# Small-head attention stages of a four-layer decoder: projections inside the block, one stacked operand for four heads

## The diff under test

The projection block is gone; its matmuls open the attention block. One-hot matmuls (`expand`) place high and low parts of each head's q and k in a group of 32 rows: 24 rows of data, two for the maximum, six empty. Both operands of all 8 units are made before the first unit. A head's scores are a matmul over its own rows of the stack: 24 rows for the maxima, 26 for the exponentials. Maxima are computed and reduced in pairs of banks (four banks in all), and the scores have two banks where they had three. The maxima are added to the query stack by matmuls into a bank, and ScalarE copies all of it. In layer 2 a second projection with swapped weight columns gives the rotated partner; in layer 3 the rotation is folded into the weights. The constants are loaded in parts, units go by batch first, and clearing of some tiles moves to GpSimd beside a norm. Cut to its core:

```diff
+    head, dim = row % 32 // DH, row % DH
+    col = np.arange(P)[None, :]
+    for name, blocks in (("q_hi_rows", (0, 2)), ("q_lo_rows", (1,)), ("k_hi_rows", (0, 1)), ("k_lo_rows", (2,))):
+        put(name, sum((col == 32 * head + DH * i + dim).astype(np.float32) for i in blocks))
+    put("one_rows", (row % 32 == 24) | (row % 32 == 25))
...
+    def attention_stage(source, w_qkv, bq, bk, bv, turned=False, folded=False, causal=False, guard=False):
...
+        units = [(b, g) for b in range(B) for g in range(4)]
...
+        MX, ST, PVB, MISC = (0, 2), (4, 5), 6, 7
+        PAIR_AT = {14: 0, 15: 1, 1: 2, 3: 3, 5: 4, 7: 5, 9: 6, 11: 7}
+        COPY, RESULT, FLUSH, ROWS = 2, 5, 9, 13
...
+        rows_of = ((turners[:, 0, :], turners[:, 1, :]), (turners[:, 2, :], turners[:, 3, :]))
...
+        def stacked(u, n):
+            if n == 1:
+                return k_all[:, u, :]
+            tile, at = (sel_flat, u) if u < 4 else ((gate_parts, u - 4) if u < 6 else (x_lo, u - 6))
+            return tile[:, at * S:(at + 1) * S]
+
+        PROJ_BANK = {(0, 0): 0, (0, 1): 1, (0, 2): 2, (0, 3): 3, (1, 0): 6, (1, 1): 7, (1, 2): 2, (1, 3): 3}
+        V_BANK = (4, 5)
+        if turned:
+            order = [(0, 0), (0, 2), (0, 1), (0, 3), (0, "v"), (1, "v"), (1, 0), (1, 2), (1, 1), (1, 3)]
+        else:
+            order = [(0, 0), (0, 1), (0, "v"), (1, "v"), (1, 0), (1, 1)]
+        number = {k: i + 1 for i, k in enumerate(order)}
...
+                def project(b, n):
+                    if n in (2, 3) and b == 1:
+                        pe.wait_ge(*proj_used.at(number[0, n]))
+                    x = source[:, tok(b)]
+                    if n == "v":
+                        for q in range(QT):
+                            ins = pe.matmul(bank_of(b, n)[:, q * P:(q + 1) * P], x[:, q * P:(q + 1) * P], wv,
+                                            start=True, stop=True)
+                    else:
+                        w = (wq, wk, rope_w[:, 0, :], rope_w[:, 1, :])[n]
+                        ins = pe.matmul(bank_of(b, n), w, x, start=True, stop=True)
+                    ins.then_inc(*proj.up())
+
+                def expand(u, n):
+                    b, g = units[u]
+                    e = 2 * u + n
+                    r = slice(32 * g, 32 * g + 32)
+                    pe.wait_ge(*lo_done.at(2 * b + n + 1))
+                    if e >= 2:
+                        pe.wait_ge(*ex_used.at(e - 1))
+                    else:
+                        pe.wait_ge(*proj_used.at(number[e, "v"]))
+                    to = bank[:, ST[e % 2], :]
+                    pe.matmul(to, rows_of[n][0][r, :], his[n][r, tok(b)], start=True, stop=False)
+                    pe.matmul(to, rows_of[n][1][r, :], los[n][r, tok(b)], start=False, stop=True
+                              ).then_inc(*ex_done.up())
+
+                def max_pair(u, i):
+                    q, jj = divmod(i, 2)
+                    n = u * NP + i
+                    if i == 0:
+                        pe.wait_ge(*ex_used.at(2 * u + 2))
+                    if n >= 2:
+                        pe.wait_ge(*mx_used.at(n - 1))
+                    elif turned:
+                        pe.wait_ge(*proj_used.at(len(order)))
                     keys = (q + 1) * P if causal else S
...
+                    for a in range(2):
+                        j = 2 * jj + a
+                        r = slice(32 * j, 32 * j + 24)
+                        to = bank[:, MX[n % 2] + a, :]
+                        ins = pe.matmul(to[:, 0:keys], stacked(u, 0)[r, q * P:(q + 1) * P], stacked(u, 1)[r, 0:keys],
+                                        start=True, stop=True)
...
+                        for a in range(2):
+                            to = bank[:, MX[n % 2] + a, :]
+                            ins = pe.matmul(to[:, q * P:(q + 1) * P], identb[:, :], causal_s[:, :], start=False,
+                                            stop=True, skip_group_check=True)
                     ins.then_inc(*mx_done.up())
...
+                def place_maxima(u):
+
...
+                    pe.matmul(bank[:, MISC, :], ident_r, stacked(u, 0), start=True, stop=False,
+                              skip_group_check=True)
                     for q in range(QT):
-                        ins = pe.transpose(bank[0:8, MISC, q * P:(q + 1) * P], max_parts[:, q, :].bitcast(F32), ident)
+                        ins = pe.matmul(bank[:, MISC, q * P:(q + 1) * P], max_flat[:, q, :], ident_r, start=False,
+                                        stop=True, skip_group_check=True)
...
-                    if m >= NS:
-                        pe.wait_ge(*exp_done.at(m - NS + 1))
+                    if m >= 2:
+                        pe.wait_ge(*exp_done.at(m - 1))
                     lo = kt * P if causal else 0
-                    st = bank[:, ST_BANKS[m % NS], :]
-                    ins = pe.matmul(st[:, lo:S], key_op(u, j)[:, kt * P:(kt + 1) * P], query_op(u, j)[:, lo:S],
+                    r = slice(32 * j, 32 * j + 26)
+                    st = bank[:, ST[m % 2], :]
+                    ins = pe.matmul(st[:, lo:S], stacked(u, 1)[r, kt * P:(kt + 1) * P], QM[r, u % 2, lo:S],
                                     start=True, stop=True)
...
+                for b, n in order:
+                    project(b, n)
+                    if (b, n) == (1, "v"):
+                        for n in range(2):
+                            expand(0, n)
+                for i in range(NP):
+                    max_pair(0, i)
+                    if i + 1 < NU:
+                        for n in range(2):
+                            expand(i + 1, n)
+                place_maxima(0)
                 for u in range(NU):
...
+                        if n in PAIR_AT and u + 1 + (n >= 14) < NU:
+                            max_pair(u + 1 + (n >= 14), PAIR_AT[n])
...
+                def rotate(b, n):
+                    f = feats[n][:, tok(b)]
+                    tmp = y_feat[:, tok(b)]
+                    dve.wait_ge(*proj.at(number[b, n]))
+                    dve.tensor_tensor(f, bank_of(b, n), K("l2_cos"), ALU.mult).then_inc(*proj_used.up())
+                    dve.wait_ge(*proj.at(number[b, n + 2]))
+                    step(dve.tensor_tensor(tmp, bank_of(b, n + 2), K("l2_sin"), ALU.mult))
+                    dve.sem_inc(*proj_used.up())
+                    step(dve.tensor_tensor(f, f, tmp, ALU.add))
+                    dve.sem_inc(*turned_done.up())
+
...
+                def reduce_pair(u, i):
+                    q, jj = divmod(i, 2)
+                    n = u * NP + i
...
+                    dve.tensor_reduce(neg_max[:, q, 2 * jj:2 * jj + 2], bank[:, MX[n % 2]:MX[n % 2] + 2, 0:keys],
+                                      X_AXIS, ALU.max, negate=True).then_inc(*mx_used.up())
...
+                    hi, lo = max_rows[:, :, :, 24], max_rows[:, :, :, 25]
+                    step(dve.tensor_copy(hi, neg_max[:, :, :]))
+                    dve.tensor_tensor(lo, neg_max[:, :, :], hi.bitcast(F32), ALU.subtract).then_inc(*mp_done.up())
...
+                def copy_rows(u, n):
+                    e = 2 * u + n
+                    act.wait_ge(*ex_done.at(e + 1))
+                    if n == 0:
+                        act.copy(stacked(u, 0), bank[:, ST[e % 2], :]).then_inc(*ex_used.up())
+                    else:
+                        act.activation(stacked(u, 1), bank[:, ST[e % 2], :], ACT.Identity, bias=K("one_rows")
+                                       ).then_inc(*ex_used.up())
...
+                    act.copy(QM[:, u % 2, :], bank[:, MISC, :]).then_inc(*m_ready.up())
...
+                for n in range(2):
+                    high(0, n)
+                for n in range(2):
+                    copy_rows(0, n)
+                for n in range(2):
+                    high(1, n)
+                for u in range(1, NU):
+                    for n in range(2):
+                        copy_rows(u, n)
+                query_rows(0)
...
+    def swap_columns(pool):
+        pool.wait_ge(loads["ld_w3"], 16)
+        src = pairs_of(W("l2_attn", 0, 256).rearrange("p (n d) -> p n d", d=P))
+        for a in range(2):
+            pool.tensor_copy(pairs_of(rope_w[:, :, :])[:, :, :, a], src[:, :, :, 1 - a])
...
-                dve.wait_ge(*v_clear.at(1))
-                constant_rows(dve)
...
+    def reset_gates(pool):
+        clear_gates(pool)
+        gate_spread(pool)
...
+    norm_stage([(y_feat, tern_w[:, :])], bias=R("l1f_bias"), beside=swap_columns)
+
+
+    layer_loads.append("ld_w3")
+    attention_stage(x_feat, W("l2_attn", 0, 384), None, None, None, turned=True, causal=True)
+    norm_stage([(att_feat[:, 0, :], W("l2_attn", 384, 512))], beside=reset_gates)
     cross_stage("l2x", None, None, None,
```

More of the change, by code:

```diff
@@ L63 @@
 ]
[L64 to L67, removed]
-]
+CONSTS_0 = [
+    ("ident", 128), ("rot", 128), ("headmask", 16), ("sel", 16), ("one_rows", 1), ("l3_cos", 1), ("l3_sin", 1),
+]
```

(159 more changed lines are left out.)

205 lines of the change are left out of this document (73 added, 132 removed).

## What the kernel has to compute

```python
q, k, v = split(x @ W_qkv + b_qkv)              # each (2, 512, 16 heads, 8)
# layer 2: q and k rotated by position; layer 3: rotated by head number; layer 0: not rotated
#   r[2i] = x[2i]*cos - x[2i+1]*sin ;  r[2i+1] = x[2i]*sin + x[2i+1]*cos
s = einsum("bqhd,bkhd->bhqk", q, k) * 8 ** -0.5  # 512 x 512 for each batch and head
# layer 2: keys after the query are masked
o = softmax(s) @ v
x = layernorm(x + o @ W_o + b_o)
```

## Baseline

| | before |
|---|---|
| median of 3 runs | 1947.09 us (1938.37 to 1950.8) |
| profiled execution, span | 1932.0 us |
| PE busy | 1533.5 us (79%) |
| DVE busy | 1240.5 us (64%) |
| ACT busy | 909.6 us (47%) |
| POOL busy | 541.3 us (28%) |

### Its profile

One profiled execution on the slowest core, in us unless ns is written; L12 is line 12 of the kernel. 1 busy time (PEld: TensorE's weight loads), 2 busy tenths in 40 slices (PEclk: granted clock), 3 DMA queues, 4 the chain that ended last, 5 costly groups with the idle time before them and its releaser, 6 DMA issues. The chain is left out here.

```text
span 1932.0 us, 20771 instructions
## 1 busy us (share of the span) xinstructions
PE 1533.5 (79%) x6779; PEld 981.2 (51%) x6779; DVE 1240.5 (64%) x2558; ACT 909.6 (47%) x1617; POOL 541.3 (28%) x410
## 2 busy tenths in 40 slices
PE   3887599986988888887954997978696967699767
PEld 2443477762444444456842554766474755344433
DVE  4664699983677777745555554746676967666344
ACT  2665477772333333332322563435565756266422
POOL 2221233310233333322222231314243422422110
PEclk8899599995999999997756897968887978699769
DMA  6000111101222232200012000002010100200000
GB/s 199 17 1 1 66 35 43 34 1 39 60 67 67 67 72 67 67 20 4 1 44 49 17 1 7 1 4 73 11 44 12 33 1 1 66 1 1 1 1 11
DMA packets 28560, 63.09 MB, mean 33 GB/s; under 512 B 6667, under 2 KB 9125, under 8 KB 27941
## 3 DMA queue, kind: packets, MB, share of 16 engines
q1 hardware_dynamic: 28021, 60.59, 11.6%
q10 hardware_dynamic: 432, 1.18, 0.3%
HBM read 26.62 MB, written 0.52 MB: 14 GB/s over the span
## 5 line engine op out<-in xcount | busy, mean ns | idle before, releaser
L1153 DVE TENSOR_REDUCE neg_max<-bank 128x1 f32<-128x512 f32 (+3 forms) x384 | 215.5, 617 | 142.7 <-PE bank L1056 89.8
L1217 ACT ACTIVATE probs<-bank 128x512 f32<-128x512 f32 (+3 forms) x384 | 192.4, 544 | 116.4 <-PE bank L1087 76.0
L1730 PE MATMUL bank<-operands,KS 128*128 128x512 f32 x768 | 224.5, 402 | 12.7 <-DVE operands L1770 12.6
L1770 DVE TENSOR_TENSOR operands<-att_feat,operands 128x512 fp32r<-128x512 f32 x256 | 223.8, 874 | 0.4
L1780 DVE TENSOR_TENSOR att_feat<-att_feat,bank 128x512 f32<-128x512 f32 x256 | 175.3, 685 | 50.5 <-ACT att_feat L1754 40.6
L1713 PE MATMUL bank<-QM,KS 128*128 128x512 f32 x512 | 206.6, 407 | 0.0
L1056 PE MATMUL bank<-KS,QM 96*128 96x512 f32 (+3 forms) x384 | 161.9, 472 | 43.4 <-ACT KS L1207 36.4
L1039 POOL TENSOR_SCALAR KS<-att_feat,consts 96x512 fp32r<-96x512 f32 x72 | 111.3, 1560 | 295.8 <-PE bank L1087 152.1
L1730 PEld LDWEIGHTS bank<-operands,KS 128*128 128x128 f32 x768 | 140.4, 188 | 57.7 <-DVE operands L1770 29.0
L1087 PE MATMUL bank<-QM,KS 128*128 128x512 f32 (+3 forms) x384 | 148.0, 419 | 24.3 <-ACT QM L1198 22.1
L1742 ACT CAST operands<-att_feat 128x512 fp32r<-128x512 f32 x256 | 156.8, 612 | 9.4 <-DVE att_feat L1780 9.4
(11 more groups left out here) (299 smaller groups left out, 2878.5 us busy)
## 6 DMA issues: line engine op xcount, KB each, us to landing
probs<-in_experts SPq DMA_DIRECT2D x32, 512.0 KB, 3.4
KS<-operands SPq DMA_DIRECT2D x96, 128.0 KB, 2.4
att_feat<-operands SPq DMA_DIRECT2D x63, 128.0 KB, 2.9
sel<-operands SPq DMA_DIRECT2D x48, 128.0 KB, 2.4
QM<-operands SPq DMA_DIRECT2D x24, 128.0 KB, 2.4
gate_parts<-operands SPq DMA_DIRECT2D x24, 128.0 KB, 2.4
weights<-in_weights SPq DMA_DIRECT2D x1, 2560.0 KB, 16.4
weights<-in_weights SPq DMA_DIRECT2D x1, 1992.0 KB, 8.1
```

What stands on the lines that cost most here:

```text
L1153: ins = dve.tensor_reduce(o, bank[:, MX_BANKS[n % NX], 0:keys], X_AXIS, ALU.max, negate=True)
L1217: act.activation(probs[:, kt % 2, j, lo:S], bank[:, ST_BANKS[m % NS], lo:S], ACT.Exp, scale=scale).then_inc(*exp_done.up())
L1730: ins = pe.matmul(bank[:, 6 + hf, :], weight_part(n, w)[:, fs], h_part[:, m % 4, x, :].bitcast(F32R), start=False, stop=(n == first + expe ...
L1770: dve.tensor_tensor(h_part[:, i % 4, 1, :].bitcast(F32R), h_buf[:, i % 3, :], h_part[:, i % 4, 0, :], ALU.subtract).then_inc(*lo_ok.up())
```

## A guess before measuring

The prediction took the three small-head attentions to run almost wholly on the path, with PE busy most of their time. Savings of 20 + 20 + 5 + 21 + 6 = 72 us gave 1875 us, between 1815 and 1925 us.

## Measured

The edit cost 7.7% of the run time.

The kernel became slower: 2120.9 us median of 4 runs (2083.2 to 2128.6) against 1948.9 us (1938.4 to 1952.4, 4 runs) before. Two of the four runs of the change (2128.4, the profiled one, and 2128.6 us) count as slow, and over the other two (2083.2 and 2113.4 us) the ratio to before is 1.077, with a 95% interval of 1.066 to 1.088. The profiled execution spans 2126.6 us against 1932.0 us, 194.6 us more.

What follows compares the result with a forecast made beforehand.

Steps and rivals of the forecast that it cites:

- 13.5 us a unit: Attention units of layers 0 and 3: each falls from 16 to 13.5 us, 20 us saved in each layer.
- about 4 to 2.5 us of PE a unit: Maxima matmuls in the units: if neighbouring heads' pairs overlap on different rows, PE time falls by this much.
- the earlier maxima: Start of each unit: maxima arrive a step or two earlier, so the 1.11 us wait for their copy goes.
- the copies taken from ScalarE: ScalarE in each unit: loses two copies, keeps 16 exponentials of 0.6 us and two copies, some 10.7 us.
- the switching eats the gain: 5 us saved: Layer 2 units: a mask matmul over all rows follows each score matmul, leaving only 5 us saved.
- 7 us saved three times: Work before the units in the three attention stages: 26 us become 19, 21 us in the sum.
- Startup and the ternary block, 6 us: Kernel startup and the ternary block: together 6 us saved.
- The way to the other side: 24 units: no overlap, costly switches or lower clock add 2 us each, less 27 us outside: 1968 us; slower 0.06.
- the clock falls with fuller waits: TensorE clock in the units: one of three reasons offered for 2 us more a unit; no separate chance.

Runs made afterwards that it cites:

- 26-row filling: The changed kernel with each score matmul issued twice into the same bank, both over 26 rows; 2225.7 us against 2120.9 us for the change.

## Afterwards

### Why the prediction was wrong

**The main cause** is the granted TensorE clock. The prediction said 72 us saved, 1875 us; the kernel took 2120.9 us, and 193 us of the 194.6 us more in its profiled execution lie in the units of the three attention stages (a unit is four heads of one batch). Score and maxima matmuls over 24 and 26 of the array's 128 rows took these stages from 0.95-0.99 of full clock to 0.51. In the kernel before, cutting the rows of these matmuls to 32 and changing nothing else put the clock at 0.50 to 0.52 and the kernel at 2214.4 us instead of 1941.8 us. In the changed kernel, taking all 128 rows and changing nothing else put the clock back to 0.99, the units from 548 us to 360 us and the kernel to 1933.9 us instead of 2120.9 us. It is shown both ways. PE was not short of work when the clock stayed low: it was busy 91% of the time in layer 0's units and 99% in layer 2's, after 88% and 94% at full clock before. The Trainium skill, page "TensorE: Matmul & The Clock Gate", section "What's actually happening", says that the clock gate is set by how busy the PE has been recently. Read as busy time of the profile, this case does not agree: 202.0 busy of 204.0 us at 0.51. The measurement decides. Why few rows lose the clock stays open, and so does what brings it back: with a full-array matmul put before each 26-row score matmul of the changed kernel it stayed at 0.53.

**The step that failed: "13.5 us a unit", 20 us saved in each of layers 0 and 3.** The prediction took a unit of 16 us, let the maxima matmuls of neighbouring heads overlap on different rows ("about 4 to 2.5 us of PE a unit"), and took the clock at which matmuls started 0.24 us apart in the kernel before as given. At the clock that was granted, matmuls on the same rows start 0.43 us apart, and eight value matmuls, which the change left alone, took 1.94 us instead of 1.06 us. The units of layers 0 and 3 came out 49 and 50 us longer than before instead of 20 us shorter. The overlap itself came as predicted: two matmuls of different row groups take 0.79 us together, with which a single one is drawn. Compared at the same half clock, the new schedule is faster: 173.5 us for layer 0's units against 191.3 us in the kernel before cut to 32 rows. Full clock alone would not have given the 20 us either, as far as was run: with all rows and full clock the changed schedule took 123.9 us against 124.5 us before. That run had no overlap of pairs, so it shows only that the earlier maxima and the copies taken from ScalarE gain nothing beside what two score banks in place of three may cost; its exponentials waited 44.0 us for scores, 38.7 us before.

**Layer 2, "the switching eats the gain: 5 us saved".** Right in kind, wrong in size: 94 us lost. Each score matmul of 26 rows is followed by a mask matmul over 128 rows, which starts when the score matmul has nearly ended, and the next head's score matmul waits for it in turn. With the masks on 32 rows (three quarters of the mask left out) and the clock still at 0.50, the units of this layer took 148.3 us instead of 201.5 us. So the full-array masks cost 53 us at half clock. An estimate from the starts of these matmuls, 0.13 us (0.62 less 0.49) for each of 128 score matmuls, gives 17 us for the switch itself; most of the rest is that neighbouring heads no longer run beside each other (two heads' scores and masks take 0.58 us with the masks on 32 rows, 1.67 us in the change). The other 41 us come with the half clock and whatever the new schedule adds here; these were not separated (with all rows and full clock the units took 112.3 us, 107.4 us before). The Trainium skill, page "TensorEngine Tiling (Array Packing)", section "Key Properties", says that changing the tiling mode, not just the tile, drains the TensorE. The trace agrees: it shows 0.62 us from a 26-row matmul to the full one after it, 0.49 us to one that stays in its rows.

**Before the units, 7 us saved three times.** The sum is near, its parts are not: 5.3 and 13.4 us saved in layers 0 and 3, 2.3 us lost in layer 2; 16.4 us instead of 21 us. In layer 2 the masks of the first unit's maxima account for 5 us: with masks on 32 rows this part took 36.3 us instead of 41.3 us. Why layer 3 saved twice what was expected was not looked into.

**Startup and the ternary block, 6 us.** Not seen. The first projection starts at 22.67 us instead of 22.94 us, and everything outside the stages is 18 us longer, not 6 us shorter; most of that lies in blocks that the change hardly touches.

**The way to the other side** that the prediction named held three things: row groups that don't overlap, switches between 32-row and full matmuls, and "the clock falls with fuller waits", together at 1968 us, with a chance of 6% for slower. Two of the three came, and the reason given for the clock was wrong, since not waits but rows lowered it. The price was 2 us a unit where it was 6.1 to 6.3 us in layers 0 and 3 and 11.8 us in layer 2. What half the clock can do to a stage that PE fills has a plain bound, an estimate from the rows before: twice PE's 112 us in layer 0, 225 us. The 173.5 us measured lie inside it, and the bound was not used.

### What to carry to other kernels

Before a change makes the matmuls of a stage that PE fills use fewer rows, price that stage at half the granted clock: here units of 124 us became 173 us although matmuls overlapped in pairs. Read the clock column for the stage after such a change first, before any wait. In this case rows of zeros were no waste: the same 26 rows of key data inside an operand of 128 rows ran at 0.99, and alone at 0.51. If row groups are used, look for full-array matmuls between them, masks too: between two 26-row ones they made layer 2's units 53 us longer. A complete mask on 32-row groups would need more matmuls than the run that showed this had, and was not tried.

### What the runs showed of the hardware

- The granted clock depended on the rows of the score and maxima matmuls at the same schedule: 0.99 with 128 and 96 rows, full for most of layer 0 and 0.67 in layer 2 with 72, 0.50 to 0.52 with 64 and with 32.
- Rows count though they hold zeros: key operands with 26 non-zero rows of 128 ran at 0.99.
- A PE that was busy 271.5 of 271.8 us, with every second score matmul over all 128 rows, was granted 0.53. With 26-row filling it was 0.51.
- Value matmuls of 128 rows and 32 columns kept the full clock in the kernel before (0.99), where they ran between matmuls of 96 and 128 rows.
- At half clock, matmuls of 512 columns on the same 32 rows start 0.43 us apart, and matmuls that alternate between 26 and 128 rows 0.72 us apart. At full clock the alternating ones start 0.43 us apart, and matmuls of 96 and 128 rows 0.24 us.
